# Attention layer: scores in pairs of heads, the output projection in another PSUM tile, the step's order rewritten

### What is the reference?

```python
q = _heads(seq_inputs @ Wq + bq)
k = _heads(seq_inputs @ Wk + bk)
v = _heads(seq_inputs @ Wv + bv)
scores = jnp.einsum('bhqd,bhkd->bhqk', q, k) / np.sqrt(HEAD_SIZE)
bias = jnp.where(graph_mask, 0.0, NEG)[:, None]
probs = jax.nn.softmax(scores + bias, axis=-1)
ctx = jnp.einsum('bhqk,bhkd->bhqd', probs, v)
ctx = ctx.transpose(0, 2, 1, 3).reshape(seq_inputs.shape[0], seq_inputs.shape[1], H)
return ctx @ Wf + bf
...
x = _layernorm(x + _L1_gnn_ref(x, L1_gnn_Wq, L1_gnn_bq, L1_gnn_Wk, L1_gnn_bk, L1_gnn_Wv, L1_gnn_bv, L1_gnn_Wf, L1_gnn_bf, adj), axis=-1)
```

### What was edited?

The scores of heads 2j and 2j+1 are now issued together by `score_pair`: both masks, and then for each half of the queries three matmuls of the one head and three of the other. A pair waits until both heads of the pair before it have been split. The output projection accumulates in `ps_t` instead of `ps_h`, and `add_residual` reads it there; transposes into `ps_t` wait for that. q, v and the output projection are issued in chunks between the other work, and the orders of TensorE, ScalarE and VectorE in the step, and in `att_to_gat`, are new. ScalarE forms the negated mask instead of VectorE. The new orders of `att_to_gat` on ScalarE and VectorE are cut here.

```diff
-        def project_part(w, hi, lo, t, k, more):
-
-            dst = ps_h[:, t, 0:C]
+        def project_part(w, hi, lo, t, k, more, ps=None):
+
+            dst = (ps_h if ps is None else ps)[:, t, 0:C]
...
         v_ps_ready = Signal(sem("v_ps_ready"), B, (ATT,))
         v_ready = Signal(sem("v_ready"), B, (ATT,))
...
-                def project_q(g):
-                    project_T(g, slot_of[ATT, WQ], range(KC)).then_inc(q_ps_ready.sem, 1)
+                def project_q(g, chunks):
+                    if 0 in chunks:
+                        pe.wait_ge(lo_ready.sem, lo_ready.at(g))
+                        pe.wait_ge(v_ready.sem, v_ready.at(g.prev()))
+                        pe.wait_ge(k_ready.sem, k_ready.at(g.prev()))
+                    last = project_T(g, slot_of[ATT, WQ], chunks)
+                    if KC - 1 in chunks:
+                        last.then_inc(q_ps_ready.sem, 1)
 
                 def project_k(g, chunks):
                     if 0 in chunks:
...
                     if KC - 1 in chunks:
                         last.then_inc(k_ps_ready.sem, 1)
 
-                def project_v(g):
-                    project(slot_of[ATT, WV], x_hi[:, g.p], x_lo[:, g.p], g.layer, bias=0)\
-                        .then_inc(v_ps_ready.sem, 1)
-
-                def score(g, h):
-                    if h == 0:
+                def project_v(g, t, k):
+                    if t == 0 and k == 0:
+                        pe.wait_ge(k_ready.sem, k_ready.at(g))
+                    project_part(slot_of[ATT, WV], x_hi[:, g.p], x_lo[:, g.p], t, k, True)
+                    if k == KC - 1:
+                        last = add_bias(ps_h[:, t, 0:C], g.layer, 0)
+                        if t == NT - 1:
+                            last.then_inc(v_ps_ready.sem, 1)
+
+                def score_pair(g, j):
+
+                    if j == 0:
                         pe.wait_ge(q_split.sem, q_split.at(g))
                         pe.wait_ge(k_split.sem, k_split.at(g))
                         pe.wait_ge(negm_ready.sem, negm_ready.at(g))
-                    pe.wait_ge(pt_lo_ready.sem, pt_lo_ready.at(g, h - 1))
-                    r = (h % 2) * DH
-                    nc.tensor.matmul(ps_b[:, h % 2, :], ident_bf[:, :],
-                                     neg_mask[g.p][:, :, :].rearrange("p t k -> p (t k)"), start=True, stop=False,
-                                     skip_group_check=True)
+                    pe.wait_ge(pt_lo_ready.sem, pt_lo_ready.at(g, 2 * j))
+                    for i in range(2):
+                        nc.tensor.matmul(ps_b[:, i, :], ident_bf[:, :],
+                                         neg_mask[g.p][:, :, :].rearrange("p t k -> p (t k)"), start=True, stop=False,
+                                         skip_group_check=True)
                     for t in range(NT):
-                        dst = ps_b[:, h % 2, t * N:(t + 1) * N]
-                        for i, (q_part, k_part) in enumerate(((0, 0), (0, 1), (1, 0))):
-                            last = nc.tensor.matmul(dst, qT[g.p][r:r + DH, q_part, h // 2, t * P:(t + 1) * P],
-                                                    kT[g.p][r:r + DH, k_part, h // 2, :], start=False,
-                                                    stop=(i == 2), skip_group_check=True)
+                        for i in range(2):
+                            r = i * DH
+                            for q_part, k_part in ((0, 0), (0, 1), (1, 0)):
+                                last = nc.tensor.matmul(ps_b[:, i, t * N:(t + 1) * N],
+                                                        qT[g.p][r:r + DH, q_part, j, t * P:(t + 1) * P],
+                                                        kT[g.p][r:r + DH, k_part, j, :], start=False,
+                                                        stop=(q_part == 1), skip_group_check=True)
                     last.then_inc(s_ready.sem, 1)
 
                 def transpose_probs(g, h):
...
 
                 def transpose_att(g):
                     pe.wait_ge(att_ready.sem, att_ready.at(g))
+                    pe.wait_ge(y_ready.sem, y_ready.at(g.prev()))
                     transpose_tiles(att_flat).then_inc(attT_ready.sem, 1)
 
-                def project_out(g, t):
-                    if t == 0:
+                def project_out(g, t, k):
+                    if t == 0 and k == 0:
                         pe.wait_ge(attlo_ready.sem, attlo_ready.at(g))
-                    project(slot_of[ATT, WF], att_hi, att_lo, g.layer, t, bias=1).then_inc(out_ready.sem, 1)
+                    project_part(slot_of[ATT, WF], att_hi, att_lo, t, k, True, ps_t)
+                    if k == KC - 1:
+                        add_bias(ps_t[:, t, 0:C], g.layer, 1).then_inc(out_ready.sem, 1)
+
+                def project_out_all(g):
+                    for t in range(NT):
+                        for k in range(KC):
+                            project_out(g, t, k)
 
                 def att_step(g):
                     n, b, ahead = g.next(), g.prev(), g.next().next()
-                    for h in range(MH):
-                        transpose_probs(g, h)
-
-                        if h == 0:
-                            pe.wait_ge(lo_ready.sem, lo_ready.at(n))
-                            pe.wait_ge(y_ready.sem, y_ready.at(b.prev()))
-                            project_q(n)
-                        if h == 1 and is_att(b):
-                            transpose_att(b)
-                        if h == 1:
-                            project_k(n, (0,))
-                        if h == 2:
-                            project_k(n, (1, 2))
-                        if h == 3:
-                            pe.wait_ge(k_ready.sem, k_ready.at(n))
-                            project_v(n)
-                        if h == 4:
-                            pe.wait_ge(attlo_ready.sem, attlo_ready.at(b))
-                            transpose_x(ahead)
-                            pe.wait_ge(v_ready.sem, v_ready.at(n))
-                        if h in (4, 5) and is_att(b):
-                            project_out(b, h - 4)
-                        attend(g, h)
-                        if h + 2 < MH:
-                            score(g, h + 2)
-                        else:
-                            score(n, h + 2 - MH)
+                    finish = is_att(b)
+                    project_q(n, (0,))
+                    transpose_probs(g, 0)
+                    project_q(n, (1,))
+                    transpose_probs(g, 1)
+                    project_q(n, (2,))
+                    if finish:
+                        transpose_att(b)
+                    attend(g, 0)
+                    score_pair(g, 1)
+                    project_k(n, (0, 1, 2))
+                    transpose_probs(g, 2)
+                    attend(g, 1)
+                    transpose_probs(g, 3)
+                    if finish:
+                        pe.wait_ge(attlo_ready.sem, attlo_ready.at(b))
+                    transpose_x(ahead)
+                    project_v(n, 0, 0)
+                    attend(g, 2)
+                    project_v(n, 0, 1)
+                    score_pair(g, 2)
+                    project_v(n, 0, 2)
+                    attend(g, 3)
+                    if finish:
+                        pe.wait_ge(lo_ready.sem, lo_ready.at(ahead))
+                        project_out(b, 0, 0)
+                    project_v(n, 1, 0)
+                    if finish:
+                        project_out(b, 0, 1)
+                    transpose_probs(g, 4)
+                    project_v(n, 1, 1)
+                    transpose_probs(g, 5)
+                    if finish:
+                        project_out(b, 0, 2)
+                    project_v(n, 1, 2)
+                    if finish:
+                        project_out(b, 1, 0)
+                    score_pair(n, 0)
+                    if finish:
+                        project_out(b, 1, 1)
+                    attend(g, 4)
+                    if finish:
+                        project_out(b, 1, 2)
+                    attend(g, 5)
...
-                    score(n, 0)
-                    score(n, 1)
+                    score_pair(n, 0)
                     pe.wait_ge(half_read.sem, half_read.at(g))
 
                 def att_to_gat(g):
 
                     n, b, ahead = g.next(), g.prev(), g.next().next()
-                    for h in range(MH):
-                        transpose_probs(g, h)
-                        if h == 0:
-                            pe.wait_ge(y_ready.sem, y_ready.at(b.prev()))
-                            values(n)
-                        elif h == 1:
-                            transpose_att(b)
-                        elif h == 2:
-                            pe.wait_ge(attlo_ready.sem, attlo_ready.at(b))
-                            transpose_th(n)
-                            bias_values(n)
-                        elif h == 3:
-                            scores(n)
```

(141 more changed lines are left out.)

### What did one profiled run look like?

The page is one execution under the profiler, slowest core; times in us unless marked ns, Lnnn a source line. Parts: engine busy times, 40 slices in busy tenths (PEclk is TensorE's granted clock), DMA queues, the critical chain, the costliest instruction groups (busy, mean ns, idle before and its releaser), DMA issues.

```text
span 2525.8 us, 72179 instructions
## 1 busy us (share of the span) xinstructions
PE 2410.6 (95%) x26720; PEld 1880.9 (74%) x26816; DVE 2057.7 (81%) x3693; ACT 1418.9 (56%) x2571; POOL 1374.8 (54%) x1329
## 2 busy tenths in 40 slices
PE   6899999996999999999999889999999999999996
PEld 4687887874767777777777577887787787887884
DVE  4999999995666666666666599999999999999997
ACT  3566666653545454545445465666666666666664
POOL 2577676774222323232323156777676777676776
PEclk9999999998999999999999999999999999999997
DMA  1222222221211111111111122222222222222221
GB/s 61 94 73 74 73 80 80 78 75 34 79 41 47 52 42 56 41 58 40 58 40 58 41 93 62 79 73 75 71 80 80 81 74 73 74 80 80 78 74 53
DMA packets 149888, 167.74 MB, mean 66 GB/s; under 512 B 45222, under 2 KB 149808, under 8 KB 149808
## 3 DMA queue, kind: packets, MB, share of 16 engines
q1 hardware_dynamic: 114992, 158.25, 19.7%
q10 hardware_dynamic: 34816, 8.40, 1.5%
HBM read 115.09 MB, written 50.33 MB: 65 GB/s over the span
## 4 chain that ended last, share of the span: by engine, by line
PE 73%; DVE 2%; issue 1%; POOL 1%; ACT 0%; ACTq 0%; POOLq 0%; DVEq 0%
PE ps_h L858 7%; PE ps_o L780 7%; PE ps_b L756 7%; PE ps_b L890 6%; PE ps_t L276 5%; PE ps_h L260 5%; PE ps_h L261 5%; PE ps_h L262 5%; PE ps_b L899 4%; PE ps_o L771 4%; PE ps_t L716 3%; PE ps_o L911 3%; PE ps_h L247 2%; PE ps_h L254 2%; PE ps_h L248 2%; PE ps_h L249 2%
## 5 line engine op out<-in xcount | busy, mean ns | idle before, releaser
L1353 DVE SCALAR_TENSOR_TENSOR buf_a<-ps_b,mask 128x512 f16<-128x512 f32 x1152 | 766.1, 683 | 52.2 <-PE ps_b L756 44.5
L780 PEld LDWEIGHTS ps_o<-buf_b,buf_a 128*128 128x128 f16 x9216 | 414.8, 98 | 85.6 <-DVE buf_a L1353 3.5
L780 PE MATMUL ps_o<-buf_b,buf_a 128*128 128x66 f16 x9216 | 451.8, 193 | 3.1 <-DVE buf_a L1353 3.1
L756 PE MATMUL ps_b<-s_parts,pick 128*128 128x256 f16 x2304 | 441.4, 274 | 3.3 <-DVE buf_a L1353 3.2
L260 PE MATMUL ps_h<-w_hi,x_hi 128*128 128x384 f16 x1152 | 377.3, 328 | 7.6 <-DVE x_lo L1326 5.6
L262 PE MATMUL ps_h<-w_hi,x_lo 128*128 128x384 f16 x1152 | 377.8, 328 | 0.0
L261 PE MATMUL ps_h<-w_lo,x_hi 128*128 128x384 f16 x1152 | 377.6, 328 | 0.0
L1205 ACT ACTIVATE probsT<-ps_b 128x512 f16<-128x512 f32 x192 | 114.7, 597 | 311.5 <-PE ps_b L899 311.4
L756 PEld LDWEIGHTS ps_b<-s_parts,pick 128*128 128x128 f16 x2304 | 203.5, 98 | 78.6 <-DVE buf_a L1353 4.2
L1063 ACT ACTIVATE x_hi<-ps_t 128x768 f16<-128x768 f32 x128 | 103.8, 811 | 191.6 <-PE ps_t L276 191.6
L1660 POOL TENSOR_TENSOR buf_b<-buf_g,buf_b 128x792 f16<-128x792 f32 x96 | 158.1, 1647 | 97.4 <-ACT buf_b L1107 97.4
(11 more groups left out here) (125 smaller groups left out, 5858.1 us busy)
## 6 DMA issues: line engine op xcount, KB each, us to landing
x_kept<-x_out SPq DMA_DIRECT2D x96, 384.0 KB, 2.5
x_in<-x_kept SPq DMA_DIRECT2D x96, 384.0 KB, 3.4
x_res<-x_kept SPq DMA_DIRECT2D x96, 384.0 KB, 3.2
x_in<-in_x SPq DMA_DIRECT2D x32, 384.0 KB, 3.4
x_res<-in_x SPq DMA_DIRECT2D x32, 384.0 KB, 3.2
out_x<-x_out SPq DMA_DIRECT2D x32, 384.0 KB, 2.4
mask<-in_adjT ACTq DMA_DIRECT2D x96, 64.0 KB, 1.9
pick<-s_parts SPq DMA_DIRECT2D x192, 6.0 KB
```

The lines of the kernel that those rows point to most:

```text
L756: last = nc.tensor.matmul(ps_b[:, h % 2, m * N:(m + 1) * N], pick[:, g.p, h, m * P:(m + 1) * P], s_parts[:, g.p, :], start=True, stop=True)
L780: last = nc.tensor.matmul(sums[:, t, h % HALF].rearrange("p r e -> p (r e)"), w_att[:, h % NW, m, t * P:(t + 1) * P], vals[g.p][:, r, m, h ...
L1353: nc.vector.scalar_tensor_tensor(w_att[:, h % NW], ps_b[:, h % 2, :].rearrange("p (m n) -> p m n", m=NT), 0.0, mask[:, g.p], op0=ALU.is_lt ...
```

### How long did it take before?

| | before |
|---|---|
| median time | 2527.8 us |
| the profiled execution | 2527.57 us, span 2525.8 us |
| TensorE matmul busy | 2410.6 us (95%) |
| TensorE weight load busy | 1880.9 us (74%) |
| VectorE busy | 2057.7 us (81%) |
| ScalarE busy | 1418.9 us (56%) |
| GpSimd busy | 1374.8 us (54%) |
| TensorE's share of the chain that ended last | 73% |

### What was predicted before the run?

It took TensorE's own queue to bound the attention layer: 2528 - 18 (fewer passages) - 30 (overlap) + 15 (idle) + 3 (layer end) = 2498 us, put at 2503 us allowing for less overlap; range 2480 to 2531 us.

### Did it help?

Change in run time: -1.1%.

The changed kernel takes 2501.12 us (median of 4, 2495.68 to 2501.58) against 2527.91 before: ratio 0.9888, 95% interval 0.9871 to 0.9905. The profiled execution took 2495.68 us, the shortest of the four, so sizes read from its trace can be up to some 5 us too favourable over the whole kernel.

A forecast was written before the change was run, and what follows sets the result against it.

The forecast's parts named there:

- TensorE sets the time of the attention layer: Attention layer, steady stretch: TensorE is busy 392.9 of 400 us, so only shortening its own queue counts, if nothing starves it.
- going in and out: Passage into the half-array scores and out: about 0.19 us per head, paid three times a step instead of six, saving 18 us.
- The overlap: Score matmuls at each of three head changes in a pair overlap, hiding 0.11 us each: 30 us, two chances in three.
- The loss: Each pair's scores wait for both heads' low parts from ScalarE and VectorE: 0.5 us idle per step, costing 15 us.
- The strongest way to the other side in the prediction: Without overlap, three pairs a step each wait 0.4 us for the second head's low part: 37 us, 2550 us; slower 0.20.
- The end of the layer: At the attention layer's end the next transpose of x waits for the residual: about 3 us more, beside 8.5 us idle.
- the mask costs nothing on ScalarE: Forming the negated mask on ScalarE instead of VectorE adds no time.
- The pairs: Gain from issuing two heads' scores together: 18 us from fewer passages and 30 us from overlap.
- the waits: TensorE idle while a pair waits for both heads' low parts: 0.5 us per step, 15 us.

### Why was the prediction right in its total and wrong in its parts?

The main cause of the 26.8 us is the overlap of score matmuls of two heads, together with fewer passages between the whole and the half array: they are worth 81 us. The new order of the step gives 58 of these back in a wait for the load of x, which the prediction did not see. With the store of finished graphs moved behind that load, the kernel takes 2442.7 us; with this and with the heads of a pair issued one after the other, 2523.7 us; the kernel before takes 2527.4 beside it. So the sum is -81 for the pairs, +58 for the wait for x, and -4 for the rest of the change: -27 us. The first two terms hold in this order only. With the wait for x in place the pairs take off 60 us (2561.6 to 2501.1), and with the heads one after the other the wait costs 38 (2561.6 to 2523.7), because a longer step hides part of it: in 400 us of the steady stretch TensorE waits 9.6 us for x then, and 22.0 with pairs.

1. That TensorE sets the time of the attention layer, as long as nothing starves it, was right. It was busy for 392.9 of 400 us before. Pairing alone, in the old order, starves it and takes 2703 us.

2. A head's mask uses the whole array and its scores half of it; going in and out was forecast at 0.19 us per head, and paid three times a step and not six it was to save 18 us. This was sized rightly. With the heads of a pair one after the other the kernel took 2561.6 us, and with both heads computed in the same half, which leaves one passage per pair, 2544.3: 17 us, or 0.18 for each of 96 pairs. The wait for x hid part of this; by the starts of TensorE's matmuls the second passage takes 0.21 us.

3. The overlap was forecast at one matmul for each of the three changes of head in a pair, 30 us, with two chances in three. This is the first term that failed, by its size. The matmuls overlap throughout, not only where the head changes: twelve take 0.83 us, and 1.48 when both heads are computed in the same half. They start as six pairs, two within 0.01 us and mostly 0.11 us from pair to pair, where twelve of one half start one by one, 0.11 us apart. (1.48 - 0.83) us for each of 96 pairs is 62 us, and with 0.21 us each for the passages, 20 us, that comes to 82, against 81 measured. The Trainium skill (TensorEngine Tiling (Array Packing), Key Properties and Theoretical Speedup) says that different tiles can execute in parallel, up to twice as fast where a small dimension, here the contraction of 64, is at most 64. The trace agrees, with twelve matmuls in 0.83 against 1.48 us. The forecast bounded the overlap at one matmul per change of head, and no row supported that bound. How the engine comes to start a matmul of the second half ahead of two of the first that stand before it in the queue is open.

4. The loss was forecast as 0.5 us of idle per step, 15 us, because a pair must wait until VectorE has written the low 16-bit parts of both earlier heads' probabilities. This step failed. No such wait of the scores stands in the steady stretch, neither in the changed kernel nor with the store moved behind the load. The one wait that the profile puts down to TensorE's matmuls there is for the load of x: 22.0 us in 400, and 46.6 us in 30 steps between the layer's first and last division. The change moves the transpose of x forward in the step, and moves ScalarE's scaling of the finished graph back, behind the split of the attention output and the negated mask. The load stands in one DMA queue behind the store, and the store waits for the scaling. Before, 12.5 us passed between issue of the load and the transpose; now 3.3, no more than the load needs. Most of that is the earlier transpose: counted from the step's division on VectorE it moved from 16.6 to 9.3 us, the load's issue from 4.1 to 5.9. Neither move was tried alone. Taking the store out of its way gives 58 us in the changed kernel and nothing in the kernel before (2528.8 us, ratio 1.0003).

5. The strongest way to the other side in the prediction, no overlap and 0.4 us of wait per pair for the low parts, at 2550 us, is near what the changed kernel takes without the overlap: 2544 us with both heads in one half, 2562 us with the heads one after the other. But the wait behind it is that for x, not that for the low parts.

6. The end of the layer was forecast 3 us longer, beside 8.5 us of idle that in truth lie in layer 2. From the last but one division of the layer to the last, the changed kernel takes 27.8 us and the kernel before 22.1, so this stretch alone grew by 5.7. What follows makes up for half of it: to the first division of layer 2 it is 63.9 against 61.1 us, 2.9 more. The size was right; of the cause named, a wait of the next transpose of x for the residual, the trace shows 1.05 us, and the rest was not taken apart.

7. That the mask costs nothing on ScalarE, where the change puts it, was not tried by itself. Its 0.65 us stand on the chain of waits, just ahead of the scaling that releases the store.

The two large terms that were missed have opposite signs. The pairs were forecast to give 48 us and gave 81 where nothing else waits; the waits were forecast to cost 15 us and cost 58. These errors, 33 and 43 us, largely cancel, so that the total, 2503 us against 2501, came out that close by luck.

### What carries over to other kernels?

In this kernel matmuls that use half the rows ran at twice the rate when those of the two halves, writing to different banks, stood three and three in the queue; longer runs of one half, and both halves in one bank, were not tried. But the pair then has to be fed, with other work between its result and the next use. When a transfer is wanted earlier in a step, look at what stands ahead of it in its queue: a store that waits for a late result holds up a load that waits for nothing. A kernel that becomes shorter by less than the work it lost has a new wait, and the idle time in front of each group of instructions names it. Its price is rather more than that idle time: 1.67 us per step here, where the profile shows 1.35 idle.

### What was not expected of the hardware?

Score matmuls that stand in the queue as three of one half and then three of the other overlap in full: 0.83 us for twelve, against 0.82 us for six of one head and 1.48 us for twelve in one half. They start two at a time, 0.01 us apart, although the queue does not alternate.
